# Other steps for the head and output projections of an attention stack, and transposes without unread products

## The edit

Jobs get other steps and places, with one list of places for segments with a feed-forward block (FFN_TAIL) and one for the others (TAIL); keep_warm is no longer called. GpSimd's normalisations and VectorE's updates of the residual are moved to match.

```diff
@@ -795,10 +795,11 @@
 
 
 
-        TAIL = ((4, 0), (4, 2), (6, 1), (6, 3), (7, 1), (7, 3))
-        HEAD = (((-4, 3), "ht"), ((-3, 1), "qt 0"), ((-3, 2), "qt 1"), ((-2, 2), "kc"), ((-2, 2), "qk 0"),
-                ((-2, 3), "qk 3"), ((-1, 1), "vg 3"), ((-1, 2), "vc"), ((-1, 2), "qk 1"), ((-1, 3), "vg 0"), ((0, 1), "qk 2"),
-                ((0, 2), "vg 1"), ((0, 3), "vg 2"))
+        TAIL = ((4, 3), (8, 0))
+        FFN_TAIL = ((4, 3), (5, 3), (7, 2), (7, 3), (8, 1), (8, 3))
+        HEAD = (((-7, 1), "ht"), ((-7, 3), "qt 0"), ((-6, 3), "qt 1"), ((-3, 1), "qk 0"), ((-3, 2), "qk 3"), ((-3, 2), "vg 0"),
+                ((-2, 1), "qk 1"), ((-2, 2), "kc"), ((-2, 3), "vg 3"), ((-1, 1), "qk 2"), ((-1, 2), "vc"), ((0, 1), "vg 1"),
+                ((0, 2), "vg 2"))
 
         def jobs_at(u, place):
             return JOBS.get((u, place), [])
@@ -807,7 +808,9 @@
         for k in range(SEGS):
             nxt = PER * (k + 1)
             last = k == SEGS - 1
-            places = [(UNITS, LAST_TAIL + n) for n in range(len(TAIL))] if last else [(nxt + n, place) for n, place in TAIL]
+            places = [(nxt + n, place) for n, place in (FFN_TAIL if has_ffn(k) else TAIL)]
+            if last:
+                places = [(UNITS, LAST_TAIL + n) for n in range(len(FFN_TAIL))]
             at(places[0], ("ot", k, 0), ("ot", k, 1))
             at(places[1], ("wo", k, 0))
             if has_ffn(k):
@@ -834,7 +837,7 @@
             X_ORDER = X_ORDER + [("e", s, c) for c in parts if now] + jobs_at(s, 1) + [("pv", s, 0)] * now + jobs_at(s, 2)
             X_ORDER = X_ORDER + [("hot", s, c) for c in parts if now] + jobs_at(s, 3)
         STEADY = len(X_ORDER)
-        for n in range(len(TAIL)):
+        for n in range(len(FFN_TAIL)):
             X_ORDER = X_ORDER + jobs_at(UNITS, LAST_TAIL + n)
         X_USE = {key: n for n, key in enumerate(X_ORDER)}
 
@@ -1006,7 +1009,6 @@
             eng.wait_ge(vdot_pool, units)
 
         PARTS = 2
-        WARM = (6, 10)
 
         WHOLE_UNITS = (2 * CH, CH)
 
@@ -1274,8 +1276,6 @@
                             last = nc.tensor.matmul(bank[:, 0:HD + 3 * H], hT[:, tile_columns(R * g + n)], cur[:, WV:WV + HD + 3 * H],
                                                     start=True, stop=True)
                         elif name == "ot":
-                            if n == 0:
-                                keep_warm(bank, WARM[g])
                             pe.wait_ge(o_ready, R * (seg + 1))
                             for r in range(R):
                                 last = nc.tensor.transpose(bank[:, r * P:(r + 1) * P], o_tok[:, r, n * P:(n + 1) * P], ident)
@@ -1723,18 +1723,14 @@
                         if tile == 0:
                             for k in range(G, GROUPS):
                                 norm("head", k)
-                        if r == 0 and seg:
-                            if has_ffn(seg - 1):
-                                norm("ffn", seg - 1)
-                                ffn_norm(seg - 1)
-                                ffn_offset(seg - 1)
-                            elif seg - 1 + GROUPS < SEGS:
-                                norm("head", seg - 1 + GROUPS)
-                        if r == R - 1:
-                            if seg and has_ffn(seg - 1) and seg - 1 + GROUPS < SEGS:
-                                norm("head", seg - 1 + GROUPS)
-                            if seg + G < SEGS:
-                                head_norm(seg + G)
+                        if r == 0 and seg >= 2 and seg - 2 + GROUPS < SEGS:
+                            norm("head", seg - 2 + GROUPS)
+                        if r == 1 and seg and has_ffn(seg - 1):
+                            norm("ffn", seg - 1)
+                            ffn_norm(seg - 1)
+                            ffn_offset(seg - 1)
+                        if r == 2 and seg + G < SEGS:
+                            head_norm(seg + G)
                     def gap_exponential(m):
 
                         some = group(m % G)
@@ -1980,10 +1976,8 @@
                         seg, q = s // PER, s % PER
 
                         tail = seg - 1 if now and seg >= 1 else None
+                        late = seg - 2 if seg >= 2 else None
                         ahead = seg + 1 if now and seg + 1 < SEGS else None
-                        ffn = tail is not None and has_ffn(tail)
-                        if q == 0 and G <= seg <= SEGS and has_ffn(seg - 2) and s <= UNITS:
-                            add_to_residual(("ff2", seg - 2, 0))
                         if now:
                             candidates(s, 0)
                             candidates(s, 1)
@@ -1993,10 +1987,15 @@
                             selected_values(UNITS - 1)
                         if s % CH and s >= 5:
                             add_terms((s - 5) // CH)
-                        if q == 5 and ahead is not None:
+                        if q == 6 and ahead is not None:
                             block_mean(ahead)
-                        if q == 7 and ffn:
-                            leaky(tail)
+                        if q == 0 and late is not None:
+                            if has_ffn(late):
+                                leaky(late)
+                            else:
+                                add_to_residual(("wo", late, 0))
+                        if q == 1 and late is not None and has_ffn(late):
+                            add_to_residual(("ff2", late, 0))
                         if now:
                             if WHOLE_UNITS[seg % G] <= q < WHOLE_UNITS[seg % G] + CH:
                                 low_part(dve, nc.vector, seg, q - WHOLE_UNITS[seg % G], low_ready)
@@ -2009,9 +2008,8 @@
                                 own_scores(seg, [4])
                                 own_block_score(seg)
                                 window_max(seg, 1)
-                        if tail is not None:
-                            if q == 4:
-                                add_to_residual(("wo", tail, 0))
+                        if q == 6 and tail is not None and has_ffn(tail):
+                            add_to_residual(("wo", tail, 0))
                         if s % CH and 3 <= s <= UNITS + 1:
                             tile = (s - 3) // CH
                             if tile % CH == 0:
```

## The computation

```python
def nsa(x, Wq, Wk, Wv, Wg, Wo):        # H=8 heads of DH=32, blocks of C=4 tokens
    q, k, v = heads(x @ Wq), heads(x @ Wk), heads(x @ Wv)
    kc, vc = blocks(k).mean(3), blocks(v).mean(3)
    sc = einsum('bhsd,bhnd->bhsn', q, kc) * scale        # scores against block means
    pc = msoftmax(sc, cmask);  oc = pc @ vc
    top_idx = top_k(where(not_own, pc, -1), 1)           # one other block per token
    of = attention over the own block and the chosen one (8 keys)
    ow = attention over this token and the one before (2 keys)
    g = sigmoid(x @ Wg)
    return (g0 * oc + g1 * of + g2 * ow) @ Wo

for l in range(2):
    for j in range(2):
        x = x + nsa(layernorm(x), ...)
    h = layernorm(x) @ W1 + b1
    x = x + where(h > 0, h, 0.01 * h) @ W2 + b2
```

## The kernel as it stood

| | before |
|---|---|
| median of 3 runs | 1135.3 us (1132.0 to 1135.95) |
| span of the profiled execution, slowest core | 1134.2 us |
| TensorE (PE) busy | 1052.4 us, 93% |
| VectorE (DVE) busy | 872.6 us, 77% |
| ScalarE (ACT) busy | 756.6 us, 67% |
| GpSimd (POOL) busy | 681.0 us, 60% |
| chain that ended last | PE 39%, DVE 30%, ACT 15%, POOL 9%, issue 7% |

### One profiled run, no edit

How to read it: one execution, slowest core, us unless ns; L and a number is a source line. 1 busy time by engine, 2 the same in 40 slices (tenths; PEclk the granted TensorE clock), 3 DMA queues, 4 the chain that set the end, 5 groups by cost and what they waited for, 6 DMA issues and landing times.

```text
span 1134.2 us, 22780 instructions; the slowest of 8 cores (1125.8 to 1134.2 us)
## 1 busy us (share of the span) xinstructions
PE 1052.4 (93%) x7524; PEld 729.8 (64%) x7524; DVE 872.6 (77%) x1801; ACT 756.6 (67%) x2365; POOL 681.0 (60%) x1072
## 2 busy tenths in 40 slices
PE   4988999999999999889998999999999998998898
PEld 2755566766676677567766676667666765665676
DVE  4363778797878887878877887888788876788786
ACT  2345687868786868667776777787768775864343
POOL 2112557586758684958676767685768677576310
PEclk9989999999999999999998999999999998998999
DMA  4000000000000000000000000000000000001000
GB/s 128 1 19 28 1 10 2 11 1 11 1 10 1 30 1 11 1 11 1 7 5 6 25 2 11 5 7 2 10 6 6 2 10 1 30 1 56 1 19 20
DMA packets 8034, 14.53 MB, mean 13 GB/s; under 512 B 1208, under 2 KB 3968, under 8 KB 7792
## 3 DMA queue, kind: packets, MB, share of 16 engines
q1 hardware_dynamic: 7920, 13.08, 3.6%
HBM read 6.80 MB, written 2.10 MB: 8 GB/s over the span
## 4 chain that ended last, share of the span: by engine, by line
PE 39%; DVE 30%; ACT 15%; POOL 9%; issue 7%; DMA 1%; SPq 0%; DVEq 0%; POOLq 0%; ACTq 0%
ACT e_tok L1136 7%; PE ps L1365 6%; DVE neg_max L1777 5%; PE ps L1326 4%; PE ps L1397 4%; DVE hot L1786 3%; DVE prod L1794 3%; DVE lg L1800 3%; DVE o_tok L1849 2%; POOL own_prod L1517 2%; DVE kv_part L1026 2%; ACT v_sel L1197 2%; PE ps L1412 2%; PE ps L1490 2%; DVE lg L1856 2%
## 5 line engine op out<-in xcount | busy, mean ns | idle before, releaser
L1136 ACT ACTIVATE e_tok<-ps,neg_max 128x128 f32<-128x128 f32 (+1 forms) x384 | 156.5, 423 | 102.8 <-DVE neg_max L1777 102.8
L1365 PE MATMUL ps<-kv_part,hot 128*128 128x256 f32 x1152 | 188.4, 306 | 0.0
L1365 PEld LDWEIGHTS ps<-kv_part,hot 128*128 128x128 f32 x1152 | 155.2, 190 | 18.2 <-issue 10.4
L1326 PE MATMUL ps<-k_mean,big_a 32*128 32x256 f32 (+1 forms) x1024 | 153.8, 376 | 4.0 <-ACT e_tok L1136 3.4
L1794 DVE TENSOR_TENSOR prod<-ps,qs 128x512 f32<-128x512 f32 x128 | 87.7, 685 | 81.9 <-ACT v_sel L1197 81.4
L999 POOL TENSOR_TENSOR terms<-v_sel,pt 128x512 f32<-128x512 f32 x126 | 146.9, 1226 | 4.9
L1849 DVE TENSOR_REDUCE o_tok<-terms 128x256 f32<-128x1792 f32 (+1 forms) x64 | 141.2, 2207 | 1.1 <-POOL terms L1553 1.1
L1786 DVE TENSOR_SCALAR hot<-e_blk,e_top 128x512 bf16<-128x512 f32 x192 | 100.9, 534 | 36.9 <-ACT e_blk L1073 34.4
L1073 ACT ACTIVATE e_blk<-ps 128x512 f32<-128x512 f32 x192 | 116.5, 633 | 18.2 <-PE ps L1397 17.1
L1397 PE MATMUL ps<-const,e_tok 128*128 128x128 f32 x768 | 123.9, 284 | 0.9 <-ACT hot L1073 0.3
L1326 PEld LDWEIGHTS ps<-k_mean,big_a 32*128 32x128 f32 x1024 | 77.2, 184 | 53.4 <-issue 41.0
(11 more groups left out here) (241 smaller groups left out, 2306.2 us busy)
## 6 DMA issues: line engine op xcount, KB each, us to landing
kv_prev<-kv SPq DMA_DIRECT2D x16, 254.0 KB
w<-nsa_w SPq DMA_DIRECT2D x1, 1050.0 KB
w<-nsa_w SPq DMA_DIRECT2D x2, 525.0 KB, 3.7
kv<-x SPq DMA_DIRECT2D x2, 512.0 KB, 7.0
x_store<-v_sel SPq DMA_DIRECT2D x2, 512.0 KB, 2.6
qs<-x_store SPq DMA_DIRECT2D x2, 512.0 KB, 3.2
own_prod<-moe_w SPq DMA_DIRECT2D x2, 512.0 KB, 4.8
out<-kv SPq DMA_DIRECT2D x4, 256.0 KB, 2.0
```

The lines of the kernel that those rows point to most:

```text
L1136: nc.scalar.activation(e_tok[:, s % 2, h, 0:n], score(s, h), ACT.Exp, bias=max_of(s)[:, h:h + 1], accum_out=sums[:, t, 0, a * HC + h:a * H ...
L1326: last = nc.tensor.matmul(score(u, h), qT[rows, a, t * P:(t + 1) * P], k_mean[rows, seg // G % 2, a, 0:n], start=pair == 0, stop=False)
L1365: last = nc.tensor.matmul(dst, one, kv_part[:, c, part, a * HC + h, :], start=(c == 0 and part == 0), stop=(c == g and part == PARTS - 1))
```

## A guess before measuring

The prediction took TensorE, busy 93% of the span, to set the pace: 1135 - 34 + 14 + 7 = 1122 us, and 1119 with a few us from evening out the steps; range 1098 to 1142 in 8 of 10.

## On the chip

The kernel now needs 17.7% more time.

| | before | after |
|---|---|---|
| median | 1135.6 us (1132.0 to 1136.3, 4 runs) | 1337.8 us (1333.4 to 1354.5, 4 runs) |
| ratio, 95% interval | | 1.1765 (1.1726 to 1.1804) |
| span of the profiled execution | 1134.2 us | 1335.3 us |
| mean granted clock of the cores | 0.978 to 0.983 | 0.883 to 0.902 |
| TensorE busy, core 5 | 1052.4 us | 1117.1 us |

The kernel became 17.7% slower. Some executions of a kernel are some per cent longer, with a lower granted clock on some of the cores; the ratios and all comparisons go by the others, so the 1354.5 us is left out of them.

A forecast was written before the change was run, and what follows sets the result against it.

The forecast's parts named there:

- That TensorE sets the pace: Whole kernel: TensorE is busy 93% of the span; its weight loads, VectorE and the exponentials keep close to it.
- The 34 us for unread products and waits for o_tok: TensorE before the output transposes: removing 128 unread products (30.6 us) and the o_tok waits (3.6 us) saves 34 us.
- That the clock would not fall without them, read from a clock of 0.9 to 1.0 with them: TensorE without the unread products: no lower clock expected, as granted clock is 0.8 or more everywhere, 0.9 in nearly all.
- The wait of ht for the head rows: ht moved from step 4 to 1, waiting for GpSimd: up to 4 us, counted 1 us in 14 segments, 14 us.
- The wait of fht for the feed-forward rows: fht in step 7, its rows only after GpSimd's second tile: counted 1 us in 7 segments, 7 us.
- Evening out steps 6 and 7: ff2 and some head projections leave for steps 0, 1, 2, 5: counted nothing, though may give a few us back.
- The strongest way to the other side: Both GpSimd waits cost their whole 4 us, 50 us net, partly hidden: about 1155 us; slower overall was given 0.20.

## Looking back

### Why the prediction was wrong

The forecast was 1119 us (1098 to 1142), faster by 1.5%; measured were 1337.8 us, slower by 17.7%.

**The main cause.** In the new places TensorE meets results that are not there yet, up to four times in a segment, and as it works in program order it stands still for 1 to 5 us each time, 2.9 us in the mean of 49 waits. It waited 41.3 us for GpSimd's normalised head rows, 25.6 us for the feed-forward rows, 21.3 us for VectorE's block mean and 54.4 us for PSUM banks that VectorE's updates of the residual had not read yet. These add up to 143 us, beside the 136 us by which its time without work grew (smaller waits grew and shrank besides, that of the pv_t transposes from 8.7 to 25.3 us). And behind the long ones among them it runs at 1.2 GHz: the mean granted clock fell from 0.98 to 0.89, and TensorE was busy for 65 us longer although 30.6 us of work were gone, so about 95 us are, by this estimate, the clock's. With the unread products put back, so that TensorE did exactly the work of before, it was busy for 1118.1 us instead of 1052.4. That the waits are the cause is shown by taking them away: with the three updates moved to the start of their steps alone the changed kernel took 1291.5 us; with ht and qt (transposes of the head rows and their projection) one step later and the block mean one step earlier besides, 1185.5 us, and the clock was back at 0.95.

**That TensorE sets the pace** held, and it is why the waits cost so much.

**The 34 us for unread products and waits for o_tok** were not there to be won. The step was to take the busy time of the products as time saved on the path. They stood in a wait for o_tok, and kept TensorE active through it. Taken out of the kernel before, with nothing else changed, they made it slower: 1158.6 and 1161.0 us beside 1136.1, with 33.2 us of waits for o_tok instead of 3.6.

**That the clock would not fall without them, read from a clock of 0.9 to 1.0 with them,** failed for the same reason. The clock was high while there were no long gaps (inside the segments of the kernel before the longest wait was 1.8 us). In the kernel before without the products it read 0.50 for the 8 us behind a wait of 2.67 us. But they are a small part of the loss: put back into the changed kernel at the new place, they gave 1334.1 and 1336.4 us, no difference, as the 31 us that they take only came back through a slightly higher clock (0.91 instead of 0.89).

**The wait of ht for the head rows** was foreseen with its chain: GpSimd waits for the maximum of the fourth tile, then needs 3.1 us. The count was 1 us in each of 14 segments, on the ground that the backlog of the other engines would hide the rest. Measured were 41.3 us in 14 waits, 2.95 us each. Little can have been hidden: the other engines soon stood still as well, and VectorE's own waits for the gathered values grew from 81.4 to 167.7 us. The upper bound of 4 us nearly held (the longest wait was 4.2 us), the discount did not.

**The wait of fht for the feed-forward rows** was counted as 7 us and was 25.6 us in 8 waits, 3.2 us each. They come only after GpSimd's second tile, and GpSimd has to wait for a maximum from VectorE first: in the segment that was read it stood still for 5.2 us and then needed 3.15 us for the rows.

**Two waits were left out altogether.** The update of the residual is behind the maxima and own scores in VectorE's step, while its bank is wanted again four jobs later: 54.4 us. Moved to the start of their steps, the updates left almost nothing of this wait and the kernel took 46 us less. The block mean went to step 6, in which TensorE needs it: 21.3 us. Neither is a job of TensorE in the diff's lists, and both could be read there: which step an update or a reduction moves to, and where in that step it stands.

**Evening out steps 6 and 7** was counted as nothing and gave nothing: in the segment that was compared they took 24.5 us instead of 20.7, with waits of 4.74 and 4.00 us in them.

**The strongest way to the other side** had the right kind of cause, waits of TensorE for GpSimd. At their full length it summed them to 50 us more, about 1185 us, and took off a part as hidden to give 1155 us. It lacked the waits for VectorE and the clock behind the long waits.

**How the parts share the loss.** The kernel before with only the new places of the head projections (and of the block mean and the normalisation that go with them) took 1262.9 us, 127 more; the changed kernel with the old places for these took 1274.3 us, 138 more from the new tail and the missing products. Together that is more than the 202 us, probably since waits of one part cover waits of the other. Of the last 50 us, from 1185.5 down to the kernel before, the waits for the feed-forward rows (25.7 us), for k_mean, the projected block means (14.0 us, before 0.6), and the missing products are the likely sources; they were not taken apart, and this share of the cause stays open.

### What to carry to other kernels

When a job of an in-order engine moves to an earlier step, compare for each operand the time at which its producer ends with the time at which the job asks, and do the same for the buffer that it needs: who reads it out, and behind what in that engine's own order. On a TensorE that is nearly always busy, count a wait of some microseconds at its full length and more than half as much again for the clock behind it (here 136 us of waits came with about 95 us of clock, and without the products in the kernel before 29 us with 23 us). Before products that nobody reads are counted as saved time, look at what stands behind them: if it is a wait, they can cost nothing, and they may keep the clock up.

### What was unexpected of the hardware

A gap of 2.67 us in TensorE's work was followed by 8 us with a granted clock of 0.50 in the kernel before without products, and a gap of 2.68 us elsewhere in the same run by a clock of 1.00. The length of one gap does not decide it alone. With ten products in such a place (2.32 us, then a wait of 0.43 us) the clock stayed at 1.00. In the changed kernel it was 0.50 and 0.58 for the next 4 us behind gaps of 4.0 and 4.7 us. So 0.98 as a mean says nothing of how near the fall is: it has to be asked where the gaps will be.

The second point is the share of this in the loss. With the 136 us more without work came about 95 us of slower work, so that waits of at most 5.3 us each made a kernel 17.7% slower.
